# Retention layer on eight cores: projections of a head in one block instead of threaded through the recurrence of the head before

**Trace summary.** One profiled execution on the slowest core, in us unless ns is written; L12 is line 12 of the kernel. 1 busy time (PEld: TensorE's weight loads), 2 busy tenths in 40 slices (PEclk: granted clock), 3 DMA queues, 4 the chain that ended last, 5 costly groups with the idle time before them and its releaser, 6 DMA issues. The chain is left out here.

```text
span 3249.5 us, 32800 instructions; the slowest of 8 cores (3192.2 to 3249.5 us)
## 1 busy us (share of the span) xinstructions
PE 2339.2 (72%) x10608; PEld 1030.8 (32%) x10608; DVE 765.0 (24%) x1625; ACT 888.1 (27%) x1674; POOL 345.9 (11%) x532
## 2 busy tenths in 40 slices
PE   0496666666528999989924966666664289999999
PEld 0242222222213444434412422222222134444444
DVE  1223232332310011211223232323323100112112
ACT  2533333333421111111035333333334211111111
POOL 4010020000030022022040200200000301210210
PEclk9698878888658999999966988888885599999999
DMA  9111030000048476477381200300000584764763
GB/s 161 54 17 28 12 49 10 17 6 12 18 86 165 101 75 65 130 71 72 98 146 49 30 17 10 49 10 17 6 12 20 97 170 93 78 76 121 70 59 111
DMA packets 309140, 202.08 MB, mean 62 GB/s; under 512 B 212080, under 2 KB 277744, under 8 KB 308848
## 3 DMA queue, kind: packets, MB, share of 16 engines
q0 software_dynamic: 248064, 96.50, 26.6%
q1 hardware_dynamic: 60912, 103.48, 10.2%
HBM read 254.45 MB, written 41.94 MB: 91 GB/s over the span
## 5 line engine op out<-in xcount | busy, mean ns | idle before, releaser
L428 PE MATMUL pp_ps<-wvg,xnT 128*128 128x512 bf16 x2048 | 494.5, 400 | 0.0
L913 PE MATMUL P<-xnT,wgu 128*128 128x512 bf16 x1536 | 351.7, 382 | 37.8 <-DMA wgu<-fuw 28.7
L420 PE MATMUL pp_ps<-xnT,wqk 128*128 128x512 bf16 x1024 | 277.8, 439 | 102.5 <-ACT vtb L448 87.9
L924 PE MATMUL P<-xnT,wgu 128*128 128x512 bf16 x1536 | 347.2, 379 | 0.0
L940 PE MATMUL P<-wd_sb,hT 128*128 128x512 bf16 x1536 | 332.2, 379 | 6.7 <-DVE hT L969 6.7
L969 DVE TENSOR_TENSOR hT<-sg_sc,P 128x1024 bf16<-128x1024 bf16 x96 | 117.3, 1222 | 933.1 <-PE P L924 933.1
L844 PE MATMUL P<-wo_sb,ogl 128*128 128x512 bf16 x1024 | 233.3, 392 | 94.1 <-DMA wo_sb<-wo 70.5
L428 PEld LDWEIGHTS pp_ps<-wvg,xnT 128*128 128x128 bf16 x2048 | 212.0, 103 | 278.7 <-issue 65.7
L952 ACT ACTIVATE sg_sc<-P 128x1024 bf16<-128x1024 f32 x96 | 98.3, 1024 | 575.1 <-PE P L913 575.0
L913 PEld LDWEIGHTS P<-xnT,wgu 128*128 128x128 bf16 x1536 | 147.0, 98 | 235.2 <-issue 72.2
L595 PE MATMUL o_ps<-vtb,atm 128*128 128x512 bf16 x128 | 58.7, 458 | 220.4 <-DVE atm L637 220.3
(11 more groups left out here) (82 smaller groups left out, 1931.0 us busy)
## 6 DMA issues: line engine op xcount, KB each, us to landing
wgu<-fgw POOLq DMA_DIRECT2D x96, 256.0 KB, 4.9
wgu<-fuw POOLq DMA_DIRECT2D x96, 256.0 KB, 5.8
ln_x<-x SPq DMA_DIRECT2D x32, 512.0 KB, 5.4
og_spill<-og_st SPq DMA_DIRECT2D x128, 128.0 KB, 1.7
ogl<-og_spill SPq DMA_DIRECT2D x128, 128.0 KB, 2.7
xc_sb<-x SPq DMA_DIRECT2D x32, 512.0 KB, 4.2
out<-o_sb SPq DMA_DIRECT2D x32, 512.0 KB, 5.6
wd_sb<-fdw POOLq DMA_DIRECT2D x48, 256.0 KB, 39.4
```

The lines of the kernel that those rows point to most:

```text
L420: ins = te.matmul(pp_ps[:, par * 512:(par + 1) * 512], wqk[:, off:off + 128], G.xnT[:, k * T + n * 512:k * T + (n + 1) * 512], start=(k == ...
L428: ins = te.matmul(pp_ps[:, par * 512:(par + 1) * 512], G.xnT[:, k * T + c * 128:k * T + (c + 1) * 128], wvg_sl(h, kind, k), start=(k == 0) ...
L913: ins = te.matmul(fgps[:, n * 512:(n + 1) * 512], wgu[:, par * 1024 + k * 128: par * 1024 + (k + 1) * 128], G.xnT[:, k * T + tok0 + n * 51 ...
L924: ins = te.matmul(fups[:, n * 512:(n + 1) * 512], wgu[:, 2048 + par * 1024 + k * 128: 2048 + par * 1024 + (k + 1) * 128], G.xnT[:, k * T + ...
```

**Old kernel.**

| what | value |
|---|---|
| two timed runs | 3261.13 and 3492.22 us (median 3376.68) |
| the profiled execution: time / span | 3251.02 us / 3249.5 us |
| TensorE matmul busy | 2339.2 us (72%) |
| ScalarE busy | 888.1 us (27%) |
| VectorE busy | 765.0 us (24%) |
| granted clock of the cores | 0.869 to 0.878 |

**Task.**

```python
xn = layernorm(x)                                    # 16 sequences x 2048 tokens x 1024
q, k = rotary(xn @ Wq), rotary(xn @ Wk)              # 4 heads x 256
v    = xn @ Wv                                       # 4 heads x 512
def step(S, qkv):                                    # per head, chunk by chunk
    attn = (qb @ kb.T) * D
    o    = attn @ vb + (qb * cross_q) @ S
    S    = gC * S + (kb * cross_k).T @ vb
    return S, o
o = rmsnorm(o, gn_weight) * silu(xn @ Wg)
s = o @ Wo
g = silu(((silu(xn @ wg.T) * (xn @ wu.T)) @ wd.T))   # int weights x 1/127
out = x + s * g
```

**Modification.** A head's 48 projection groups stand together ahead of its recurrence, for every head, and use the banks of `U_ps`, which the recurrence uses later. wq and wk are loaded whole, once per sequence; wv and wg per head, into one buffer, issued when the head before has done its projections. In the recurrence the scores and key transposes (`at_kt`) and the mask are made two chunks ahead, the state update is split into two halves of 512 columns, and the transposes for the output and for the keys have separate banks (`ogT_ps`, `kt_ps`).

```diff
-        @blk.tensor
-        def _(te):
-            wh_wait(te, 0)
-            for idx, item in enumerate(PL[0]):
...
-                emit_prod_mm(te, 0, idx, item)
-            for h in range(H):
...
+            @blk.tensor
+            def _(te, h=h, b=b, wl_h=wl_h):
+                if h == 0:
+                    WG(te, sWQK.h, wl0 + 16 * 2 * KC)
+                WG(te, sS.h, b["st"])
+                grp = 0
+                for wsb in (wq_sb, wk_sb):
+                    for n in range(4):
...
+                        for d in range(2):
+                            par = grp % 2
+                            WG(te, sPE.h, b["pe"] + grp - 1)
+                            for k in range(KC):
+                                ins = te.matmul(
+                                    U_ps[:, par * 512:(par + 1) * 512],
...
+                WG(te, sWH.h, wl_h)
+                for wsb in (wv_sb, wg_sb):
+                    for c in range(NCH):
...
+                at_kt(0)
+                at_kt(1)
                 for c in range(NCH):
                     par = c % 2
                     if c >= LAG:
                         og_tr(c - LAG)
-                    WG(te, sAT.h, b["at"] + c)
-                    for d in range(2):
-                        ins = te.matmul(at_ps[:, par * 128:(par + 1) * 128],
...
-                    sTk.inc(ins)
                     WG(te, sAT.h, b["at"] + c + 1)
                     WG(te, sOE.h, b["oe"] + c - 1)
-                    WG(te, sS.h, b["st"] + min(c, 15))
+                    WG(te, sS.h, b["st"] + 2 * c)
                     ins = te.matmul(o_ps[:, par * 512:(par + 1) * 512],
...
                     WG(te, sKT.h, b["kt"] + c + 1)
-                    WG(te, sS.h, b["st"] + min(c, 15))
                     for d in range(2):
+                        WG(te, sS.h, b["st"] + 2 * c + d - 1)
                         ins = te.matmul(U_ps[:, d * 512:(d + 1) * 512],
...
-                    sTu.inc(ins)
-                    if sched is not None:
-                        for idx, item in sched[c]:
-                            emit_prod_mm(te, h + 1, idx, item)
+                        sTu.inc(ins)
+                    if c + 2 < NCH:
+                        at_kt(c + 2)
...
                     if c < NCH - 1:
-                        WG(v, sTu.h, b["tu"] + c + 1)
-                        ins = v.scalar_tensor_tensor(
-                            out=Sb[(c + 1) % 2][:, :], in0=Sb[c % 2][:, :],
...
+                        for d in range(2):
+                            WG(v, sTu.h, b["tu"] + 2 * c + d + 1)
+                            ins = v.scalar_tensor_tensor(
+                                out=Sb[(c + 1) % 2][:, d * 512:(d + 1) * 512],
...
+                    if c + 2 < NCH:
+                        mask(c + 2)
```

More of the change, by code:

```diff
@@ L326, in _phase_attn @@
     nc = G.nc
-    (sTp, sPE, sRP, sGT, sTa, sTk, sTo, sTu, sTog, sAT, sS, sRr,
-     sOT, sOGv, sKT, sOE, sOGE) = (G.sTp, G.sPE, G.sRP, G.sGT,
+    (sWL, sWH, sTp, sPE, sRP, sGT, sTa, sTk, sTo, sTu, sTog, sAT, sS, sRr,
+     sOT, sOGv, sKT, sOE, sOGE) = (G.sWL, G.sWH, G.sTp, G.sPE, G.sRP, G.sGT,
                                    G.sTa, G.sTk, G.sTo, G.sTu, G.sTog, G.sAT,
@@ L339, in _phase_attn @@
     PS = lambda n, sh, dt: es.enter_context(nc.psum_tensor(f"{n}{s}", sh, dt))
-    wqk = SB("wqk", [128, 2 * 2 * KC * 256], BF16)
-    wvg = SB("wvg", [128, 2 * 2 * KC * 512], BF16)
+    wq_sb = SB("wq_sb", [128, KC * D], BF16)
+    wk_sb = SB("wk_sb", [128, KC * D], BF16)
+    wv_sb = SB("wv_sb", [128, KC * 512], BF16)
+    wg_sb = SB("wg_sb", [128, KC * 512], BF16)
     qT = SB("qT", [128, 2 * T], BF16)
@@ L347, in _phase_attn @@
     eraw = SB("eraw", [128, 4 * 512], BF16)
-    gtmp = SB("gtmp", [128, 4 * 512], BF16)
+    gtmp = SB("gtmp", [128, 2 * 512], BF16)
     atm = SB("atm", [128, 2 * 128], BF16)
@@ L354, in _phase_attn @@
     og_st = SB("og_st", [128, 2 * 512], BF16)
+    sq_scr = SB("sq_scr", [128, 512], F32)
     x_sb = SB("ln_x", [128, 4 * D], F32)
@@ L360, in _phase_attn @@
     at_ps = PS("at_ps", [128, 2 * 128], F32)
[L361 to L369, removed]
-    with es, nc.Block() as blk:
[L372 to L508, removed]
@@ L510, in _ln_extra @@
+    kt_ps = PS("kt_ps", [128, 2 * 256], BF16)
+    ogT_ps = PS("ogT_ps", [128, 512], BF16)
+    lnps = PS("lnps", [128, D], BF16)
+    with es, nc.Block() as blk:
+        wl0 = sWQK.n
+        b_h0 = dict(tp=sTp.n, rp=sRP.n, pe=sPE.n)
         def _ln_extra(sc, w):
-            emit_prod_evac(sc, 0, 2 * (w - 1), PL[0][2 * (w - 1)])
-            emit_prod_evac(sc, 0, 2 * (w - 1) + 1, PL[0][2 * (w - 1) + 1])
-        ln_e0, ln_tr = _emit_ln(G, s, blk, x_sb, scr, xn_sb, mix_ps, _ln_extra)
+            _emit_qk_evac(G, sc, b_h0, eraw, U_ps, w - 1)
+        ln_e0, ln_tr = _emit_ln(G, s, blk, x_sb, scr, xn_sb, lnps, _ln_extra)
@@ L536, in _ @@
-        @blk.tensor
-        def _(te):
-            wh_wait(te, 0)
-            for idx, item in enumerate(PL[0]):
-                if item[0] == "qk" and item[2] == 0 and item[1] < 4:
-                    n = item[1]
-                    for tc in range(4 * n, 4 * n + 4):
-                        ln_tr(te, tc)
-                    WG(te, sLNe.h, ln_e0 + 4 * (n + 1))
-                if item[0] in ("v", "g"):
-                    WG(te, sLNe.h, ln_e0 + item[1] + 1)
-                emit_prod_mm(te, 0, idx, item)
-            for h in range(H):
-                b = B[h]
-                sched = mk_sched(h + 1) if h + 1 < H else None
-                if sched is not None:
-                    wh_wait(te, h + 1)
-                te.wait_ge(sRP.h, b["rp"] + 8)
-                WG(te, sPE.h, b["pe"] + 48)
-                def og_tr(c, h=h, b=b):
+            for k in range(KC):
+                g.dma_start(out=wq_sb[:, k * D:(k + 1) * D],
+                            in_=G.wq_d[k * 128:(k + 1) * 128, :]).then_inc(sWQK.h, 16)
+                g.dma_start(out=wk_sb[:, k * D:(k + 1) * D],
+                            in_=G.wk_d[k * 128:(k + 1) * 128, :]).then_inc(sWQK.h, 16)
@@ new lines, in _, with og_tr @@
+            sWQK.n += 16 * 2 * KC
+        for h in range(NHEADS):
+            b = dict(tp=sTp.n, pe=(b_h0["pe"] if h == 0 else sPE.n), rp=sRP.n,
+                     gt=sGT.n,
+                     ta=sTa.n, tk=sTk.n, to=sTo.n, tu=sTu.n, tog=sTog.n,
+                     at=sAT.n, st=sS.n, rr=sRr.n, ot=sOT.n, ogv=sOGv.n,
+                     kt=sKT.n, oe=sOE.n, oge=sOGE.n,
+                     sp=[sSPs[0].n, sSPs[1].n])
+            @blk.gpsimd
+            def _(g, h=h, b=b):
+                WG(g, sTp.h, b["tp"])
+                for k in range(KC):
+                    g.dma_start(out=wv_sb[:, k * 512:(k + 1) * 512],
+                                in_=G.wv_d[k * 128:(k + 1) * 128, h * 512:(h + 1) * 512]
+                                ).then_inc(sWH.h, 16)
+                    g.dma_start(out=wg_sb[:, k * 512:(k + 1) * 512],
+                                in_=G.wgt_d[k * 128:(k + 1) * 128, h * 512:(h + 1) * 512]
+                                ).then_inc(sWH.h, 16)
+                sWH.n += 16 * 2 * KC
+            wl_h = sWH.n
+            @blk.tensor
[6 more added lines that the diff above has]
+                    for n in range(4):
+                        if h == 0 and wsb is wq_sb:
+                            for tc in range(4 * n, 4 * n + 4):
+                                ln_tr(te, tc)
+                        if h == 0:
+                            WG(te, sLNe.h, ln_e0 + 4 * (n + 1))
+                        for d in range(2):
+                            par = grp % 2
+                            WG(te, sPE.h, b["pe"] + grp - 1)
+                            for k in range(KC):
+                                ins = te.matmul(
+                                    U_ps[:, par * 512:(par + 1) * 512],
+                                    wsb[:, k * D + (2 * h + d) * 128:
+                                        k * D + (2 * h + d + 1) * 128],
+                                    G.xnT[:, k * T + n * 512:k * T + (n + 1) * 512],
+                                    start=(k == 0), stop=(k == KC - 1))
+                            sTp.inc(ins)
+                            grp += 1
+                WG(te, sWH.h, wl_h)
+                for wsb in (wv_sb, wg_sb):
+                    for c in range(NCH):
+                        par = grp % 2
+                        WG(te, sPE.h, b["pe"] + grp - 1)
+                        for k in range(KC):
+                            ins = te.matmul(
+                                U_ps[:, par * 512:(par + 1) * 512],
+                                G.xnT[:, k * T + c * 128:k * T + (c + 1) * 128],
+                                wsb[:, k * 512:(k + 1) * 512],
+                                start=(k == 0), stop=(k == KC - 1))
+                        sTp.inc(ins)
+                        grp += 1
+            @blk.scalar
+            def _(sc, h=h, b=b):
+                WG(sc, sTo.h, b["to"])
```

(210 more changed lines are left out.)

20 lines of the change are left out of this document (1 added, 19 removed).

**Predicted.** The prediction took round trips between engines, not TensorE, as the limit. It counted 59 us per sequence from projection blocks and a shorter recurrence, 118 us for two, off 3256 us: 3138 us, range 3060 to 3225 us.

**After the run.** Change in run time: -4.1%.

| | before | after |
|---|---|---|
| median | 3260.4 us | 3121.39 us |
| profiled execution: time / span | 3251.02 / 3249.5 us | 3118.32 / 3116.6 us |

The ratio of after to before is 0.9585, with a 95% interval of 0.9562 to 0.9609: 4.1% faster. (A few executions of either kernel were disturbed and much longer; the ratios leave them out, the medians don't.)

The account below looks back on a forecast made before the run.

Parts of the forecast that it names:

- 2 x 27 us for the blocks and 2 x 32 us for the order: Heads of two sequences: gain from taking projections out of the chunks and from reordering the recurrence, 118 us together.
- The price of a recurrence alone, 100 us: Last head of a sequence before the change: its recurrence, with no projections threaded in, was taken to last 100 us.
- over by about 930 us: End of the last head's recurrence in a sequence before the change, started at 829.9 us.
- the start at 238 us: Start of head 0's recurrence before the change, from which three threaded heads were priced at 197 us each.
- About 92 us: Recurrence alone after the change: about 92 us instead of 100, ScalarE's in-order copies keeping back much of the gain.
- 3.5 to 4.1 us: Plain chunk of the new recurrence, one with no normalising behind it: estimated length 3.5 to 4.1 us.
- 4.2 us apart: Plain chunks before the change: their products were said to begin 4.2 us apart or more.
- about 2 us shorter: Each fourth chunk, where TensorE stands 7.97 us during normalising: the stall stays, shortened by about 2 us.
- 59: Gain per sequence in us: 3 x (197 - 88 - 92) + (100 - 92); two sequences give 118 us.
- forecast 88: One head's block of 384 projection matmuls: 83 us at the full granted clock, about 88 us with the hand-over.
- The feared case: Slower kernel: recurrence stays 100 us, projections at mean clock 0.8 take 104 plus 5 us; about 3330 us; slower 0.12.
- The start was counted as nothing: Weight loads ahead of the first matmul: they change shape, but no gain or loss was counted for them.

**Why the prediction was right, and where its parts were off.**

The forecast was 3138 us (3060 to 3225), faster; the kernel took 3121.39 us, 4.1% less than before. Sum and direction held. The split of the sum between its causes did not.

**The main cause is the order of the recurrence: the scores and the mask made two chunks ahead.** In the kernel before, a chunk's products wait for a mask that VectorE makes in the same chunk, 89.6 us of waiting in three heads. With the new order alone, projections left threaded as before, the kernel took 3140.21 us (ratio 0.9645 to before). The projections in blocks alone, with the old order, gave 3188.12 us (0.9805). With only scores and mask put back in their chunk and everything else of the change kept, it took 3282.93 us (1.0099): the gain was gone, and more, since the lead of the keys that was left costs time of its own. What the lead of scores and mask is worth without that of the keys was not run.

**On top of that order the blocks bring nothing in the heads.** These are the stretches from the first score product of a sequence to the end of its last output transpose, first and second sequence, on the profiled core of each run:

| | the heads, us |
|---|---|
| before | 707.2 + 710.8 = 1418 |
| projections in blocks, old order | 685.5 + 685.9 = 1371 |
| new order, projections threaded | 647.3 + 655.8 = 1303 |
| both (the changed kernel) | 651.8 + 650.6 = 1302 |

The two parts overlap: blocks take 47 us off the old order and 1 us off the new one. The kernel times say the same: 0.9645 with the order alone (0.9597 to 0.9694) and 0.9585 with both (0.9562 to 0.9609) have intervals that overlap. The forecast had counted, for two sequences, 2 x 27 us for the blocks and 2 x 32 us for the order; the order alone takes 115 us off the heads. That the sum came out is luck in this respect.

A plain chunk, one behind which nothing is normalised, shows what the order is worth, and what ScalarE's copy of the transposed keys out of PSUM (the key copy) costs. These are the times between the starts of its first products in four runs, each at half the granted clock (0.50):

| | mask in its chunk | mask two chunks ahead |
|---|---|---|
| key copy not waited for | 5.23 us (old order, blocks) | 4.04 us (key copy earlier) |
| key copy waited for | 5.84 us (only the keys ahead) | 4.66 us (the changed kernel) |

Within the lower line only the lead of scores and mask differs, and within the right column only the place of the key copy; the run at 5.23 us differs from both its neighbours in more (keys in their own chunk, state update whole). The lead of scores and mask takes 1.2 us off a chunk, the wait for the key copy puts 0.6 us back on.

**The price of a recurrence alone, 100 us, was misread.** The prediction took "over by about 930 us" from a stretch, 930 to 975 us, in which TensorE still does 22 matmuls: 20 of them are the last transposes for the output, until 938.9 us. The recurrence took 109.1 us. A threaded head was misread too, by less: the start at 238 us is that of the first product with the state, which comes in the second chunk; the recurrence starts at 231.8 us, and a threaded head takes 199.4 us, not 197. With these numbers a head of before done in blocks costs 86.3 + 109.1 = 195.4 us, 4 us less than a threaded one; with 100 us the blocks seemed to bring 197 - 88 - 100 = 9 us a head, and the order 8 us. With blocks and the old order a head measured 107.4 + 85.4 = 192.8 us, 6.6 us less.

**"About 92 us" for the new recurrence was too low: 98.3 us.** The prediction saw that ScalarE's copies, kept in order, hold back the lead, but sized it too small: it gave a plain chunk 3.5 to 4.1 us, and it took 4.66 us. (Before, a plain chunk took 5.34 us once the output transposes run; the "4.2 us apart" of the prediction holds for the first chunks alone.) The fourth chunks went nearly as forecast (about 2 us shorter): 9.6 to 10.5 us instead of 11.4. What was missed is the key copy. The key transposes two chunks ahead may start only when the key copy of the chunk before has been made, and that copy stands last in ScalarE's queue of a chunk: 1.49 us of waiting in a plain chunk, 7.64 us at a fourth one, 115.8 us in three heads. With only that copy moved a chunk earlier the recurrence took 83.8 to 87.6 us and the kernel 3014.13 us.

The wait is the program's own: `WG(te, sKT.h, b["kt"] + cc)` ahead of the key transposes of chunk `cc` asks for the copies of all chunks before it, and so for that of the other of the two key buffers. Both buffers lie in one PSUM tensor of 1 KB per partition. The Trainium skill's page "PSUM — Partial Sum Buffer", section "PSUM bank collisions raise a hardware error", says that two engines must not use one 2 KiB bank on the same partitions at once, whatever the addresses in it, which would be a reason to ask for the copy of the other buffer; no run here shows it, and two buffers in banks of their own were not tried.

**Two errors met each other.** Recurrence alone: 109.1 instead of 100 before, 98.3 instead of 92 after, so its gain is 10.8 us instead of 8. Three heads: 3 x (199.4 - 86.3 - 98.3) = 44.4 us instead of 51. Per sequence that is 55.2 us where the prediction had 59.

**The projections ran as forecast.** A block of 384 matmuls took 86.3 us (forecast 88) at a granted clock of 0.97 to 0.98, straight after recurrences at 0.61 to 0.64. The feared case, blocks at a mean clock of 0.8, did not come.

**The start was counted as nothing and brought 14 us.** TensorE's waits for weights, summed over both sequences, fell from 117.6 to 103.1 us in the mean of the cores. It is hardly the shape of the loads: with q and k loaded by head again and the first wait for all four matrices, they were 105.6 us and the kernel took 3124.55 us. Whether head 1's loads, issued right behind head 0's in the kernel before, are the cause stays open. On the two profiled cores these waits fell by 14.4 us (120.8 to 106.4); with the 115.5 us of the heads that is 130 us of the 132.9 us between the two spans.

**The state update in halves did nothing.** Whole again, the kernel took 3118.47 us (0.9599): behind the mask comes the key copy, not the state.

**What to carry to other kernels.**

When a round trip between engines sets a stage, taking one operation off it pays only down to the next wait in the same ring: the lead of the mask ended at the wait for the key copy. Ask of each engine's queue what stands ahead of the copy that the lead needs, and move the copy together with the lead; a lead without it can be slower than none (the keys ahead alone: 5.84 us a chunk against 5.23). Two parts that each gain alone (1.95% and 3.55% here) are not summed before it is known whether they act on the same waits: together they gave 4.15%. And before a stage is priced, its end is read from its last instruction, tail included, not from a window in which it seems to be quiet.

**What the runs showed of the hardware.**

The granted clock in the recurrence rose as its waits fell, which no term of the prediction had. It was 0.52 in a recurrence of 118.0 us (mask back in its chunk), 0.55 at 107.4 us (old order, blocks), 0.62 at 98.3 us (the changed kernel) and 0.78 at 84.8 us (key copy earlier), and the product with the state took 633, 604, 576 and 494 ns in the mean of these runs. The matmuls are the same.

Moving the key copy took 103 us off the eight recurrences of the profiled core (785 to 682 us), where its wait alone, 0.6 us in each of 16 chunks, makes about 77 us. Three first products in a row, behind a fourth chunk, show what came on top; first the changed kernel, then the one with the key copy earlier:

```profile
268.33 0.63 PE L556 MATMUL o_ps<-vtb,atm 128*128 128x512 bf16 x1
...
272.98 0.63 PE L556 MATMUL o_ps<-vtb,atm 128*128 128x512 bf16 x1
...
277.62 0.63 PE L556 MATMUL o_ps<-vtb,atm 128*128 128x512 bf16 x1
```

```profile
432.37 0.58 PE L556 MATMUL o_ps<-vtb,atm 128*128 128x512 bf16 x1
...
436.41 0.38 PE L556 MATMUL o_ps<-vtb,atm 128*128 128x512 bf16 x1
...
439.77 0.38 PE L556 MATMUL o_ps<-vtb,atm 128*128 128x512 bf16 x1
```

In the changed kernel the two chunks took 4.65 and 4.64 us, both at a granted clock of 0.50. With the key copy earlier they took 4.04 and 3.36 us, the second at a granted clock of 1.00. In these chunks a shorter wait went with the higher clock, and with it the matmuls beside the wait took less time as well.

Two state updates of 512 columns take more than one of 1024: 684 ns each in the kernel after (154.3 us busy in all), 1221 ns for the whole one before (146.6 us in all).
